# Whole context chunks for the key statistics, and a new division and order of the short steps between VectorE, GpSimd and ScalarE

**Profiler page.** One profiled execution on the slowest core, in us unless ns is written; L12 is line 12 of the kernel. 1 busy time (PEld: TensorE's weight loads), 2 busy tenths in 40 slices (PEclk: granted clock), 3 DMA queues, 4 the chain that ended last, 5 costly groups with the idle time before them and its releaser, 6 DMA issues.

```text
span 1103.1 us, 35511 instructions
## 1 busy us (share of the span) xinstructions
PE 995.0 (90%) x14918; PEld 828.7 (75%) x14918; DVE 941.2 (85%) x2177; ACT 758.3 (69%) x1564; POOL 755.2 (68%) x1115
## 2 busy tenths in 40 slices
PE   0367789999999999999999999999999999999898
PEld 0245677878888788788888888878888788788777
DVE  4676788888988998889899989988999899888886
ACT  4666786767777677777777777777777777676541
POOL 2566777676877777678867767778677677776451
PEclk9987999999999999999999999999999999999999
DMA  9810000101101010001110000111101000100000
GB/s 229 221 35 21 21 21 21 31 12 31 31 31 30 21 31 17 25 31 31 31 31 21 31 18 25 31 31 30 31 21 30 16 27 31 30 22 12 11 11 29
DMA packets 39951, 38.90 MB, mean 35 GB/s; under 512 B 4464, under 2 KB 39536, under 8 KB 39792
## 3 DMA queue, kind: packets, MB, share of 16 engines
q1 hardware_dynamic: 39408, 36.59, 11.7%
q0 software_dynamic: 384, 0.04, 0.0%
HBM read 28.23 MB, written 8.39 MB: 33 GB/s over the span
## 4 chain that ended last, share of the span: by engine, by line
PE 48%; POOL 21%; DVE 15%; ACT 6%; DMA 4%; issue 4%; SPq 2%; POOLq 0%; DVEq 0%
PE ps L2441 7%; PE ps L2486 7%; PE ps L2474 6%; PE ps L2443 6%; PE ps L2442 6%; PE ps L2456 3%; PE ps L2520 3%; POOL y L519 3%; DMA x_in<-in_x 2%; PE ps L2496 2%; POOL k_lo L501 2%; DVE o_x L1534 2%; PE ps L2511 2%; DVE z L1494 2%; PE ps L2479 2%
## 5 line engine op out<-in xcount | busy, mean ns | idle before, releaser
L2441 PE MATMUL ps<-we_hi,h_hi 128*128 128x512 f32 (+2 forms) x640 | 238.0, 372 | 2.6 <-DVE h_lo L1563 0.9
L1494 DVE SCALAR_TENSOR_TENSOR z<-ps,gate,z 128x256 f32<-128x256 f32 x512 | 233.2, 465 | 7.4 <-PE ps L2443 3.5
L2443 PE MATMUL ps<-we_hi,h_lo 128*128 128x512 f32 (+2 forms) x640 | 224.0, 350 | 0.0
L2442 PE MATMUL ps<-we_lo,h_hi 128*128 128x512 f32 (+2 forms) x640 | 223.8, 350 | 0.0
L2474 PE MATMUL ps<-qf,kf 64*64 64x192 f32 (+1 forms) x2048 | 152.1, 365 | 33.0 <-POOL kf L575 15.1
L2441 PEld LDWEIGHTS ps<-we_hi,h_hi 128*128 128x128 f32 x640 | 120.3, 188 | 30.5 <-DVE h_lo L1558 11.0
L568 POOL TENSOR_TENSOR q_lo<-x_raw,q_hi 128x512 fp32r<-128x512 f32 x32 | 41.3, 1290 | 141.8 <-ACT q_hi L1083 141.7
L2443 PEld LDWEIGHTS ps<-we_hi,h_lo 128*128 128x128 f32 x640 | 120.3, 188 | 17.2
L2442 PEld LDWEIGHTS ps<-we_lo,h_hi 128*128 128x128 f32 x640 | 120.7, 189 | 11.4
L2479 PEld LDWEIGHTS ps<-qf,kf 64*64 64x64 f32 x2048 | 106.3, 136 | 6.3
L2486 PE MATMUL ps<-att,v 128*32 128x256 f32 (+1 forms) x2048 | 104.2, 333 | 4.3 <-POOL att L526 1.5
(11 more groups left out here) (234 smaller groups left out, 3083.4 us busy)
## 6 DMA issues: line engine op xcount, KB each, us to landing
c_in<-in_ctx SPq DMA_DIRECT2D x64, 128.0 KB, 2.7
x_in<-in_x SPq DMA_DIRECT2D x32, 256.0 KB, 2.7
out<-z SPq DMA_DIRECT2D x32, 256.0 KB, 2.8
c_chunk<-in_ctx SPq DMA_DIRECT2D x30, 128.0 KB, 5.2
c_chunk<-in_ctx SPq DMA_DIRECT2D x14, 256.0 KB, 5.0
stage<-in_L_ffn_We SPq DMA_DIRECT2D x2, 1024.0 KB, 8.3
c_chunk<-in_ctx SPq DMA_DIRECT2D x4, 64.0 KB, 4.6
stage_q<-in_L_ffn_Wq SPq DMA_DIRECT2D x1, 256.0 KB, 9.4
```

Source lines behind the costliest of these rows:

```text
L1494: return dve.scalar_tensor_tensor(out=z[b % 2][:, t, :], in0=ps[:, bank, offset:offset + D], scalar=gate[:, t, ex:ex + 1], in1=z[b % 2][:, ...
L2441: pe.matmul(out, a_hi(c), b_hi(c), start=(c == 0), stop=False)
L2442: pe.matmul(out, a_hi(c), b_lo(c), start=False, stop=False)
L2443: last = pe.matmul(out, a_lo(c), b_hi(c), start=False, stop=(c == C - 1))
```

**Old kernel.**

- median of 3 runs: 1103.62 us (1099.28 to 1104.14)
- the profiled execution: 1104.86 us, its span 1103.1 us
- TensorE busy: 995.0 us, 90% of the span
- VectorE busy: 941.2 us, 85%
- ScalarE busy: 758.3 us, 69%
- GpSimd busy: 755.2 us, 68%
- TensorE busy in 0 to 100 us: 0.96 + 11.17 + 27.80 = 39.9 us
- TensorE busy in 1050 to 1103 us: 48.28 us
- scores (L2474) waiting for GpSimd's `kf`, 200 to 1000 us: 15.1 us in 23 waits
- VectorE busy, 200 to 1000 us: 712.3 us, or 28 us for each of 25.6 batches

**Task.**

```python
# attention: Performer features, causal, 16 heads of 16
proj_q = einsum('bhld,dm->bhlm', q * scale, random_features)      # the same for k
h_k = -0.5 * sum(k * k, -1);  k_stab = max(h_k)                   # over ALL batches and tokens
q_prime = nc * (exp(proj_q) + KERNEL_EPS)
k_prime = nc * (exp(h_k + proj_k - k_stab) + KERNEL_EPS)
num, den = causal sums of (q' . k') v and of q' . k'
den = den + 2 * NORM_STAB * (abs(den) <= NORM_STAB)
x = x + tanh(g_xattn) * num / den                                 # query = layernorm(x), key = value = ctx
# feed-forward, on xl = layernorm(x)
h = rmsnorm(xl, gamma1);  q = h @ Wq + bq;  k, v = split((h @ Wdown + bdown) @ Wup + bup)
out = softmax(q . k over the heads of one token) @ v
y = xl + out @ Wo + bo
h2 = rmsnorm(y, gamma2);  gate = softmax(h2 @ Wg + bg)            # 8 experts
x = x + tanh(g_ffn) * (y + sum_e gate[e] * (h2 @ We[e]))
```

**Modification.** The chunks for the key statistics are loaded in one transfer of whole rows instead of three transfers that put two blocks of 64 tokens in exchanged places; the exchange is kept for the attention's own copy of the context (`c_in`). So that the half norms still match, `less` now writes them to a new tile `hk_less`, with the halves of the second 128 tokens moved between partitions. On VectorE the pairs of instructions of `den`, `o_x` and `h2_lo` become one each; on ScalarE `h2_hi` becomes one. The variance steps go to GpSimd. The gate's softmax takes a negated logit and a minimum, ScalarE applies the bias and sums in the same instruction (two instructions in place of one), and GpSimd multiplies by the reciprocal and by `tanh_f`. Step orders in all five programs, the PSUM banks and the semaphore counts are new. The diff, cut:

```diff
-BANK = dict(av0=0, av1=3, dn=5, first=0, fk0=0, fk1=6, fk2=4, fk3=5, fq0=2, fq1=3, fq2=7, fq3=4, h20=1, h21=0, ht=2,
-            kv0=2, kv1=6, mm00=4, mm01=0, mm02=7, mm03=7, mm0g=1, mm10=5, mm11=6, mm12=3, mm13=6, mm1g=0, nd0=2,
-            nd1=3, o=7, otr=4, pv0=1, pv1=2, qq=7, s=2, stab=0, x000=1, x001=7, x010=2, x011=4, x100=4, x101=5,
-            x110=3, x111=7, y00=5, y01=0, y10=1, y11=6)
+BANK = dict(av0=0, av1=3, dn=5, first=0, fk0=0, fk1=6, fk2=4, fk3=5, fq0=4, fq1=2, fq2=7, fq3=3, h2=0, ht=1, kv0=7,
+            kv1=6, mm00=4, mm01=0, mm02=7, mm03=7, mm0g=0, mm10=5, mm11=6, mm12=3, mm13=6, mm1g=1, nd0=2, nd1=3, o=4,
+            otr=4, pv0=1, pv1=2, qq=1, s=5, stab=0, x000=1, x001=7, x010=5, x011=4, x100=4, x101=2, x110=7, x111=3,
+            y00=0, y01=2, y10=1, y11=6)
...
+        hk_less = sb("hk_less", [P, NB, T, H])
...
         def half_norms(b):
-            held = hk[:, b * T:(b + 1) * T, :] if b else hk_first[:, :, :]
+            held = hk_less[:, b] if b else hk_first[:, :, :]
             return held.rearrange("p t (a e) -> p t a e", e=2)
...
                     sp.wait_ge(*at("key_sums", b - 7))
                 at_, n = batches_of(b + 1)
-                held = c_chunk[(b + 1) % CHUNK_BUFFERS][:, 0:n * T, :].rearrange("p (b t) d -> p b t d", t=T)
-                src = ctx_d[at_:at_ + n, :, :].rearrange("b (q p) d -> p q b d", p=M)
-                sp.dma_start(held[:, :, 0, :], ctx_d[at_:at_ + n, 0:P, :].rearrange("b p d -> p b d")).then_inc(*ctx_in.up(b))
-                for c in range(2):
-                    sp.dma_start(held[M * c:M * c + M, :, 1, :], src[:, 3 - c]).then_inc(*ctx_in.up(b))
+                sp.dma_start(c_chunk[(b + 1) % CHUNK_BUFFERS][:, 0:n * T, :], rows(ctx_d, at_, n)).then_inc(*ctx_in.up(b))
...
             def g_r_(b):
...
+                pool.tensor_scalar(var_f[:, 0, :], mvg[:, :, 1], LN_EPS, 1.0, ALU.add, ALU.mult)
+                pool.tensor_scalar(var_f[:, 1, :], mvg[:, :, 1], 1.0 + RMS_EPS, RMS_EPS * LN_EPS, ALU.mult, ALU.add).then_inc(*up("var_f", b))
+                pool.wait_ge(*at("var_f", b))
                 pool.tensor_tensor(r_f[:, :, :].rearrange("p a b -> p (a b)"), var_f[:, :, :].rearrange("p a b -> p (a b)"),
                                    neg_half[:, 0:2 * T], ALU.pow).then_inc(*up("r_f", b))
                 pool.wait_ge(*at("r_f", b))
...
+            def gate_(b):
+                pool.wait_ge(*at("grec", b))
+                if b == 31:
...
+                pool.tensor_tensor(gb[:, :, :], gx[:, :, :], gr[:, :].unsqueeze(2).to_broadcast([P, T, E]), ALU.mult).then_inc(*up("share", b))
+                pool.wait_ge(*at("share", b))
+                pool.tensor_scalar(gate[:, :, :], gb[:, :, :], tanh_f[:, 0:1], 1.0, ALU.mult, ALU.mult).then_inc(*up("gate", b))
+
...
                 pool.tensor_scalar(shift[:, :], mv[:, :, 0], -1.0, 1.0, ALU.mult, ALU.mult)
+                pool.tensor_scalar(var_e[:, :], mv[:, :, 1], LN_EPS, 1.0, ALU.add, ALU.mult).then_inc(*up("var_e", b))
+                pool.wait_ge(*at("var_e", b))
                 pool.tensor_tensor(rstd[:, :], var_e[:, :], neg_half[:, 0:T], ALU.pow).then_inc(*up("rstd", b))
...
             def slot(n):
-                g_r_(n)
-                v_bd_(n - 1)
-                m10_(n + 1)
-                q_r_(n + 2)
-                m11_(n + 1)
-                r2_(n - 2)
-                q_lo_(n + 2)
-                o_n_(n - 1)
-                pk3_(n + 2)
-                d_v_(n)
-                yb_(n - 1)
-                v1_(n + 2)
-                pq0_(n + 2)
-                pq3_(n + 2)
-                pk0_(n + 2)
-                pk2_(n + 2)
-                k_lo_(n + 3)
-                pq1_(n + 2)
-                pq2_(n + 2)
-                pk1_(n + 2)
-                z0_(n - 1)
-                x1_(n + 1)
-                m01_(n + 2)
-                m00_(n + 2)
-
+                gate_(n - 1)
+                k_lo_(n + 4)
+                pk3_(n + 3)
+                z0_(n)
+                x1_(n + 2)
+                m01_(n + 3)
+                m00_(n + 3)
+                g_r_(n + 2)
+                m10_(n + 3)
+                r2_(n)
+                q_r_(n + 4)
+                v_bd_(n + 1)
+                m11_(n + 3)
+                pk2_(n + 4)
+                q_lo_(n + 4)
+                o_n_(n + 1)
+                pk1_(n + 4)
+                d_v_(n + 2)
+                v1_(n + 4)
+                yb_(n + 1)
+                pq1_(n + 4)
+                pk0_(n + 4)
+                pq0_(n + 4)
+                pq2_(n + 4)
+                pq3_(n + 4)
...
-            def h2_hi1_(b):
-                act.wait_ge(*at("h2_t1", b))
-                act.activation(h2_hi[b % 2][:, 1, :], ps[:, BANK["h21"], 0:L], ACT.Copy).then_inc(*up("h2_hi1", b))
-
-            @per_batch
-            def h2_hi0_(b):
-                act.wait_ge(*at("h2_t0", b))
-                act.activation(h2_hi[b % 2][:, 0, :], ps[:, BANK["h20"], 0:L], ACT.Copy).then_inc(*up("h2_hi0", b))
+            def h2_hi_(b):
+                act.wait_ge(*at("h2_t", b))
+                act.activation(flat(h2_hi[b % 2]), ps[:, BANK["h2"], :], ACT.Copy).then_inc(*up("h2_hi", b))
...
             def gexp_(b):
                 act.wait_ge(*at("gm", b))
-                act.activation(gx[:, :, :], gb[:, :, :], ACT.Exp).then_inc(*up("gexp", b))
+                for t in range(T):
+                    last = act.activation(gx[:, t, :], ga[:, t, :], ACT.Exp, scale=-1.0, bias=gm[:, t:t + 1], accum_out=gs[:, t:t + 1])
+                last.then_inc(*up("gexp", b))
...
             def den_(b):
                 dve.wait_ge(*at("nt_t", b))
-                for t in range(T):
-                    last = dve.tensor_scalar(den3[:, 0, t, :], nd(t)[:, :, HD], M * NORM_STAB, None, ALU.is_le)
-                last.then_inc(*up("den_s", b))
+                dve.tensor_scalar(den3[:, 0], nd[:, :, :, HD], M * NORM_STAB, None, ALU.is_le).then_inc(*up("den_s", b))
                 dve.wait_ge(*at("den_s", b))
-                for t in range(T):
-                    last = dve.scalar_tensor_tensor(out=den3[:, 1, t, :], in0=den3[:, 0, t, :], scalar=2.0 * M * NORM_STAB,
-                                                    in1=nd(t)[:, :, HD], op0=ALU.mult, op1=ALU.add)
-                last.then_inc(*up("den_d", b))
+                dve.scalar_tensor_tensor(out=den3[:, 1], in0=den3[:, 0], scalar=2.0 * M * NORM_STAB, in1=nd[:, :, :, HD],
+                                         op0=ALU.mult, op1=ALU.add).then_inc(*up("den_d", b))
                 dve.wait_ge(*at("den_d", b))
                 dve.reciprocal(den3[:, 2], den3[:, 1]).then_inc(*up("den", b))
             @per_batch
             def o_x_(b):
                 dve.wait_ge(*at("den", b))
-                for t in range(T):
-                    last = dve.scalar_tensor_tensor(out=o_x[:, t, :].rearrange("p (h d) -> p h d", d=HD), in0=nd(t)[:, :, 0:HD],
-                                                    scalar=tanh_x[:, 0:1], in1=den3[:, 2, t, :].unsqueeze(2).to_broadcast([P, H, HD]),
-                                                    op0=ALU.mult, op1=ALU.mult)
-                last.then_inc(*up("o_x", b))
+                dve.scalar_tensor_tensor(out=o_x[:, :, :].rearrange("p t (h d) -> p t h d", d=HD), in0=nd[:, :, :, 0:HD],
+                                         scalar=tanh_x[:, 0:1], in1=den3[:, 2].unsqueeze(3).to_broadcast([P, T, H, HD]),
+                                         op0=ALU.mult, op1=ALU.mult).then_inc(*up("o_x", b))
             @per_batch
             def bqq_(b):
                 dve.wait_ge(*at("qq", b))
-                if not b:
-                    dve.wait_ge(*at("wo_lo"))
...
-            def h2_lo1_(b):
-                if b in (0, 1, 2, 3, 28, 30, 31):
-                    dve.wait_ge(*at("h2_hi1", b))
-                dve.tensor_tensor(h2_lo[b % 2][:, 1, :], ps[:, BANK["h21"], 0:L], h2_hi[b % 2][:, 1, :].bitcast(F32), ALU.subtract).then_inc(*up("h2_lo1", b))
-
-            @per_batch
-            def h2_lo0_(b):
-                dve.wait_ge(*at("h2_hi0", b))
-                dve.tensor_tensor(h2_lo[b % 2][:, 0, :], ps[:, BANK["h20"], 0:L], h2_hi[b % 2][:, 0, :].bitcast(F32), ALU.subtract).then_inc(*up("h2_lo0", b))
+            def h2_lo_(b):
+                dve.wait_ge(*at("h2_hi", b))
+                dve.tensor_tensor(flat(h2_lo[b % 2]), ps[:, BANK["h2"], :], flat(h2_hi[b % 2]).bitcast(F32), ALU.subtract).then_inc(*up("h2_lo", b))
...
             def ga_(b):
-                dve.wait_ge(*at("mm0g", b))
-                if b in (1, 2, 3, 29, 31):
-                    dve.wait_ge(*at("mm1g", b))
+                dve.wait_ge(*at("mm1g", b))
+                if b in (0, 1, 31):
+                    dve.wait_ge(*at("mm0g", b))
                 for t in range(T):
-                    last = dve.tensor_tensor(ga[:, t, :], ps[:, BANK[f"mm{t}g"], D:D + E], b_g[:, :], ALU.add)
```

(266 more changed lines are left out.)

1618 lines of the change are left out of this document (780 added, 838 removed).

**Estimate beforehand.** The prediction took TensorE to bound the steady part, busy 194.19 of 200 us. It summed 1103.6 us less 8 us for the steady part and 1 us for the start to 1095 us, range 1082 to 1108.

**Effect.** The kernel now needs 3.7% less time.

The changed kernel takes 1062.54 us (1061.67 to 1063.04, 4 runs) against 1103.88 us for the kernel before on the same chips: a ratio of 0.9634, 95% interval 0.9607 to 0.966. It is 3.7% faster, 41 us, and the forecast was 1095 us.

What follows compares the result with a forecast made beforehand.

Steps and rivals of the forecast that it cites:

- its idle time is all that can be won: Steady part: about 0.9 us of TensorE idle in each batch of about 31.2 us, some 28 us over 31 batches.
- a chain over VectorE and GpSimd to the last key feature: Steady part: VectorE 4.0 us from denominators to `down`, GpSimd 8.7 us to the last `kf`; scores wait 0.6 us a batch.
- its net of 0.25 us a batch, 8 us: Steady part: gain left after VectorE's savings on the chain and GpSimd's added steps, 0.25 us a batch, 8 us in all.
- about 2.5 us a batch off VectorE: Steady part: VectorE loses about 2.5 of its 28 us a batch, only some 0.4 us of it on the chain.
- five small steps of GpSimd: Steady part: GpSimd gains about 1.5 us; two of the five stand right ahead of the last `kf` and may eat the gain.
- 1 us as the net: Start: the new order may save 1 or 2 us, moving halves of `hk` costs less than one; 1 us gained.
- whole chunks move the same bytes: Start: scores wait for all keys, DMA engines busy 0.96 of the first 28 us at 229 GB/s; bytes stay the same.
- The way to the other side: Each batch: GpSimd waits for `grec`, holding the last key feature back 0.4 us: 1116 us; slower by over 0.5% had 0.14.

**Why the prediction was wrong.**

The forecast was 1095 us, 9 us off the 1103.6 us of before, and the change took off 41 us. The direction was right, the size was not.

**What gave the time.** The main cause is the new orders of the steps, with their banks. Alone, with the short steps and the three transfers a chunk as before, they gave a ratio of 0.9758, which is 26.7 us. In the profile of that kernel 15.9 us lie ahead of batch 6 and the rest behind. Whole chunks added to them gave 4.7 us (0.9715), and the merged and moved short steps 8.9 us (0.9634). Whole chunks alone on the kernel before gave 0.42%, on top of the orders 0.43%, so these parts add up. The two kernels without the short steps have a few waits more than the change (two of them, for `yb` and `z0`, in every batch), which is in the 8.9 us. Orders and banks were not tried apart.

**What bounds the steady part.** The prediction said that TensorE bounds it and that its idle time is all that can be won. That held: from batch 6 to batch 26 idle time fell from 1.01 to 0.33 us a batch, busy time only from 30.44 to 30.35. It also said that the idle time comes from a chain over VectorE and GpSimd to the last key feature (`kf`). That held too. In the kernel before the scores waited 13.1 us in these 20 batches for it, in the kernel after not at all.

**The step that failed in the steady part** is its net of 0.25 us a batch, 8 us. The batch became 0.77 us shorter (31.45 to 30.68), 15.4 us over 20 batches and 21.9 us from batch 6 to the end. The prediction counted only the work that the chain loses and put the new orders at nothing here. It did not ask which of the steps between the denominators and `down` have to be there. With the three transfers and the short steps as before, all the orders and banks together gave 30.95 us a batch. With `down` put ahead of two steps of other batches (`h2_lo`, `a13`) and the three waits that this needs, and nothing else changed, the kernel before went from 31.45 to 31.02 us a batch and to a ratio of 0.9919; `down` then started 1.05 us earlier. So one move in VectorE's order gives 0.43 us a batch where all the orders and banks give 0.50. Two kernels with the same steady program differed by 0.14 us a batch, so these figures say that the one move gives most of it, and not how much exactly. With `down` also ahead of the query bias the wait for the key features went as well, but one of 0.69 us came, because the query features use bank 7 after the bias; the batch took 31.14 us.

**Less work on VectorE.** The prediction took about 2.5 us a batch off VectorE, 0.4 us of it on the chain, and let five small steps of GpSimd, about 1.5 us, take 0.15 us of that back. VectorE's busy time fell by 1.9 us a batch (28.1 to 26.3 over the same 20 batches), and GpSimd's rose by 1.3 us. With the short steps put back into the changed kernel the batch took 31.00 instead of 30.68 us, so they are worth 0.32 us a batch. That this is near the forecast is luck, for it did not come over that chain. On the chain the short steps save 0.32 us on VectorE (from the denominators to `down` 2.54 us with them put back, 2.22 us in the changed kernel), and GpSimd's part becomes 0.26 us longer (8.48 and 8.74 us), as the two steps of the gate, 0.49 us, stand in it. That nearly cancels, and in neither kernel do the scores wait for the last `kf`. With the short steps put back TensorE's waits for VectorE's `z` come to 5.5 us in the 20 batches, in the changed kernel to 3.0 us; but its idle time differs by only 0.08 us a batch and its busy time by 0.24 us, and what makes up the latter is not shown.

**The start.** The second step that failed is "1 us as the net". The start of the span to batch 0 (the start of VectorE's transpose `p_t` of that batch) became 13.9 us shorter, and the next six batches 6.0 us. The reason given, that whole chunks move the same bytes, was the wrong measure. In the kernel before SyncE's queue set the rate: three issues of 0.6 us for 512 KB are 1.93 us, back to back, though the DMA engines' share was 0.96 of the first 28 us. In the changed kernel the share was 0.95 and the rate 297 instead of 229 GB/s, so a share near 1 did not mean that the engines could move no more. With whole chunks alone the last chunk left 8.8 us earlier, of which 3.3 us reached the scores of batch 0. VectorE's sums of squares have become the next limit there: in the changed kernel SyncE waited for them 12.8 us in 9 times, and they are 12.3% of the chain of waits in the first 120 us. The larger part of the start is the order of the first batches: with the orders alone the scores of batch 0 came no earlier (49.69 against 48.98 us), but from them to those of batch 3 it took 67.2 us instead of 79.7. One exchange in it (query features of batch 1 ahead of the numerators of batch 0) is worth 4.0 us at the `p_t` of batch 0, but only about 1.5 us at the end. Which other exchanges give the rest is open; the order of VectorE's steps on the weights was not tried alone.

**The way to the other side** was that GpSimd would wait for the reciprocal of the gate in each batch. From 200 to 1000 us it waited for it 3 times, 5.0 us in all, and the scores waited for none of it. VectorE waited 24 times there for GpSimd's `gate`, 12.2 us, but it is not the engine that bounds the steady part.

**What to carry to other kernels.**

When one engine is 97% busy and the rest of its time is a wait, follow the chain back and ask of each step on it whether it has to stand there: a step of another batch that happens to be in line costs as much as the work itself, and moving it adds no work, but what it passes can become the next wait, as a bank did here. Load of an engine and its place in the chain are two things: the short steps took 1.9 us a batch off VectorE and gave 0.32 us. Count transfers as well as bytes: with many transfers in a row, compare the spacing of the issues on the queue with the time that the bytes need, and see what the queue waits for. Time won at the start can be lost again before the end, so a start is judged by the end of the run.

**What the runs showed of the hardware.**

- An issue of a transfer on SyncE's queue took 0.60 us for 128 KB, and for 256 KB too, and 0.5 to 0.6 us for the first four of nine transfers of 512 KB in the changed kernel. These nine left every 1.57 us on average (14.13 us), that is 334 GB/s, with SyncE's waits for free buffers in it. The Trainium skill ("DMA: Bandwidth & Descriptors", Bandwidth) advises large transfers; the runs here agree, with 229 against 291 GB/s over the first 28 us by whole chunks alone.
- The same small VectorE instruction can take three times as long by what GpSimd does beside it. `gate` (16 elements, two inputs in SBUF) took 633 ns in the kernel before and 249 ns in the kernel with the new orders and the old steps. In the kernel before it began in 23 of 25 batches between 2 ns after and 44 ns before the start of a step of GpSimd that lasts 0.62 us, took 637 to 686 ns, and ended about 20 ns after it:

```profile
597.09 0.64 DVE L1615 SCALAR_TENSOR_TENSOR gate<-gx,tanh_f,gr 128x16 f32<-128x16 f32 x1
```

```profile
597.09 0.62 POOL L444 TENSOR_SCALAR qf<-qf 128x512 f32<-128x512 f32 x1
```

  Once, at 218.70 us, it began 145 ns before such a step and took 235 ns. With the new orders and the old steps it mostly began about 60 ns before the end of one such step and took 233 to 240 ns. The Trainium skill ("SBUF — State Buffer", Who interferes with whom) says that a VectorE instruction with two SBUF inputs contends with a GpSimd instruction that reads SBUF, and that the order of issue decides which one blocks. The times here agree that one of the two waits; the order of the starts in the profile does not tell which, as VectorE waited although it is shown as starting up to 44 ns earlier.
- TensorE's granted clock was 0.83 of full speed from 56 to 125 us in the kernel before and 0.93 in the kernel after, that is 2 x 0.17 x 69 = 23 us and 2 x 0.07 x 69 = 10 us at the lower level of 1.2 GHz. In the kernel before it was low again when TensorE had waited 3.55 us for the query features of batch 1: eight score matmuls took 1.12 us then (at 72.55 us) and 0.65 us at 55.64 us. With whole chunks alone the clock there was 0.83, with the orders alone 0.95, so it rose with the orders and not with the chunks. How much of the gain at the start this is was not isolated. The rows, before and then after:

```profile
56.00:125.00 69.00, 47.02 (x756) 35.98 (x749) 47.16 (x99) 46.92 (x93) 45.30 (x62) 0.83 0.08 24
```

```profile
56.00:125.00 69.00, 51.32 (x960) 40.63 (x956) 54.45 (x101) 54.31 (x108) 59.04 (x91) 0.93 0.08 25
```
